# Slot-update products in three split passes, with one raw buffer for the context rows and the last stage's second weights loaded in that stage

**Trace summary.** How to read it: one execution, slowest core, us unless ns; L and a number is a source line. 1 busy time by engine, 2 the same in 40 slices (tenths; PEclk the granted TensorE clock), 3 DMA queues, 4 the chain that set the end, 5 groups by cost and what they waited for, 6 DMA issues and landing times. The chain is left out here.

```text
span 999.9 us, 22829 instructions
## 1 busy us (share of the span) xinstructions
PE 931.0 (93%) x7535; PEld 784.5 (78%) x7535; DVE 730.7 (73%) x2201; ACT 518.5 (52%) x1498; POOL 465.3 (47%) x640
## 2 busy tenths in 40 slices
PE   3999999999999999988999999999999995499997
PEld 3788888888888788976888898998988983266664
DVE  3889999999998675875566777777776677544552
ACT  1888888888888677644333434333444324012111
POOL 8677776777675468764022222122312212345432
PEclk9999999999999899998999999999999995699999
DMA  9301001000100112328100013400000007411110
GB/s 265 106 25 31 20 19 37 20 19 20 36 3 3 42 53 77 93 57 256 34 1 1 1 30 96 124 7 13 19 1 1 1 1 265 141 36 41 38 35 7
DMA packets 39540, 51.90 MB, mean 52 GB/s; under 512 B 6027, under 2 KB 35488, under 8 KB 39426
## 3 DMA queue, kind: packets, MB, share of 16 engines
q1 hardware_dynamic: 37410, 45.82, 14.7%
q0 software_dynamic: 2016, 4.64, 1.7%
HBM read 46.74 MB, written 4.62 MB: 51 GB/s over the span
## 5 line engine op out<-in xcount | busy, mean ns | idle before, releaser
L626 ACT ACTIVATE cx<-cT,nmax 112x375 f32<-112x375 f32 x256 | 153.3, 601 | 10.8 <-DVE nmax L822 8.4
L814 DVE CUSTOM_DVE_ANT_0 cT<-ps,maskf 112x375 f32<-112x375 f32 x256 | 128.1, 542 | 8.1 <-PE ps L341 7.3
L2061 POOL TENSOR_TENSOR tr<-hT,wihT 128x448 f32<-128x448 f32 x24 | 27.6, 1149 | 217.3 <-ACT wihT L1745 217.3
L354 PE MATMUL pt<-ident,cx 112*125 112x112 f32 x768 | 123.0, 284 | 3.2 <-ACT cx L626 1.5
L354 PEld LDWEIGHTS pt<-ident,cx 112*125 112x125 f32 x768 | 100.9, 188 | 26.5 <-issue 17.1
L1718 ACT ACTIVATE e<-pc,nb,kr 125x112 f32<-125x112 f32 x144 | 62.0, 442 | 53.4 <-DVE nb L1828 53.4
L2242 PE MATMUL e_ph<-e_up,e_xT 128*128 x168 | 80.8, 606 | 1.7 <-DVE e_xT L2464 1.7
L2340 ACT ACTIVATE e_th<-e_ph 128x512 f32<-128x512 f32 x21 | 12.5, 597 | 112.4 <-PE e_ph L2242 112.4
L1588 PEld LDWEIGHTS pc<-qT,cT 128*125 128x125 f32 x576 | 68.2, 189 | 3.3 <-ACT e L1718 1.2
L940 DVE SCALAR_TENSOR_TENSOR x_ext<-ps,gates,x_ext 112x256 f32<-112x256 f32 x128 | 52.8, 477 | 24.6 <-PE ps L516 24.4
L1599 PE MATMUL pu<-cx,e 125*112 125x257 f32 x288 | 69.7, 382 | 0.4
(11 more groups left out here) (347 smaller groups left out, 2738.7 us busy)
## 6 DMA issues: line engine op xcount, KB each, us to landing
e_up<-in_up_dram SPq DMA_DIRECT2D x8, 1024.0 KB, 14.0
ctxT<-in_ctxT_dram SPq DMA_DIRECT2D x16, 375.0 KB, 3.1
cx<-in_ctx_dram SPq DMA_DIRECT2D x48, 125.0 KB
cT<-in_ctxT_dram SPq DMA_DIRECT2D x16, 375.0 KB
rows<-in_ctx_dram SPq DMA_DIRECT2D x12, 375.0 KB
down<-in_down_dram SPq DMA_DIRECT2D x8, 512.0 KB, 7.0
down<-in_w_dram SPq DMA_DIRECT2D x2, 1024.0 KB, 11.9
x_rows<-x_ext SPq DMA_DIRECT2D x4, 455.0 KB, 3.4
```

Of the source, the lines that this page charges most:

```text
L354: m = pe.transpose(pt[:KP, j % 2, kt * S:(kt + 1) * S], ex[:, i % RING, kt * KP:(kt + 1) * KP], ident[:S, :S])
L626: act.activation(ex[:, i % RING, :], sm[:, i % RING, :], ACT.Exp, bias=nmax[par][:, i % H:i % H + 1], accum_out=esum[par][:, h:h + 1]).the ...
L814: dve.tensor_tensor_reduce(sm[:, i % RING, :], ps[:S, j, 0:KEYS], maskf[par][:], 1.0, -3.4028234e38, ALU.mult, ALU.max, mx[par][:, i % H:i ...
```

**Timings so far.**

| what | before |
|---|---|
| median of 3 runs | 1001.05 us (1000.88 to 1002.46) |
| the profiled execution | 1001.69 us, span 999.9 us |
| TensorE busy | 931.0 us, 93% |
| VectorE, ScalarE, GpSimd busy | 730.7, 518.5, 465.3 us |
| 640 to 680 us: TensorE, VectorE, ScalarE, GpSimd busy | 40.00, 29.88, 17.18, 8.13 us |
| 480 to 800 us, granted TensorE clock | 1.00 in each stretch of 40 us |
| slot updates (L1599), 480 to 835 us | 264 TensorE instructions, busy 64.0 us |
| loads of `up`, last stage | from about 834 to 857 us at 400 to 424 GB/s |

**Reference program.**

```python
def _L1_xattn_ref(slots, P, Wq, Wk, Wv, gru_wih, gru_whh, gru_bih, gru_bhh, slot_norm_w, input_norm_w):
    Pn = rmsnorm(P, input_norm_w)
    k_proj = Pn @ Wk.T
    v_proj = Pn @ Wv.T
    for _ in range(NUM_ITERS):
        sn = rmsnorm(slots, slot_norm_w)
        q_proj = sn @ Wq.T
        scores = jnp.einsum('bkd,bmd->bkm', q_proj, k_proj) * SCALE
        attn = jax.nn.softmax(scores, axis=-2)
        attn = attn / (jnp.sum(attn, axis=-1, keepdims=True) + EPS)
        updates = jnp.einsum('bkm,bmd->bkd', attn, v_proj)
        slots = gru_cell(updates, slots, gru_wih, gru_whh, gru_bih, gru_bhh)
    return slots

def _L1_ffn_ref(x, scale, centroids, up_w, down_w):
    xn = _rms_norm(x, scale)
    ids = jnp.argmin(_dist2(xn, centroids), axis=-1)
    for e in range(N_EXPERTS):
        h = jnp.einsum('bsd,dh->bsh', xn, up_w[e])
        a, g = jnp.split(h, 2, axis=-1)
        y = jnp.einsum('bsh,hd->bsd', a * jax.nn.silu(g), down_w[e])
        out = jnp.where((ids == e)[..., None], y, out)
    return out + x
```

**Modification.** Each slot update becomes three groups of fp32r products, 9 instructions instead of 6: high shares by high rows, high shares by low rows, low shares by high rows. Rows get one column more (258, the last one zero). The rounding copies (`shares_high`, `context_high`) go to ScalarE and the subtractions (`shares_low`, `context_low`) to GpSimd; shares are split in every unit, rows once for each group. The rows now land in one raw buffer, whose next load waits for the split of the last; the shares pass through three buffers instead of four. The orders of TensorE, ScalarE, VectorE and GpSimd within a period are written anew, and the gate's wait for the updates moves behind its products with the hidden state. The second weights of the large experts are no longer loaded in `phase_3` but in the last stage, queued behind the first weights, and the first product with them waits for all of them. Some buffers share memory.

```diff
@@ -1397,12 +1397,12 @@
     UNITS = NG * ROUNDS
     HB = 3
     passes = ((0, 0), (0, 1), (1, 0))
-    C_IN = 16 * (KT + 1) * GB
-
-    ones = sb("ones3", [P, P])
+
+    ones, small = in_row[:, 0:P], in_row[:KP, P:P + 4 * GB * KT].rearrange("p (k i t) -> p k i t", k=4, i=GB)
     mhalf = sb("mhalf3", [P, 1])
     rsq, row_ms = t["rsq"], sb("row_ms", [KP, GB * KT])
-    cx = [t["cx0"], sb("cx1", [KP, GB, KT, D + 1])]
+    raw = t["cx0"]
+    cs = [[sb(f"cx_{part}{p}", [KP, GB, KT, D + 2], F32R) for part in ("hi", "lo")] for p in range(2)]
     cT = [t["cT0"], sb("cT1", [P, GB, DC, KEYS])]
     hT = [sb(f"hT{g}", [P, DC, GN]) for g in range(HB)]
     hs = [[sb(f"h_{part}{g}", [P, DC, GN], F32R) for part in ("hi", "lo")] for g in range(2)]
@@ -1410,25 +1410,28 @@
     kr = [sb(f"kr{g}", [KP, GB * KT]) for g in range(2)]
     st, mv, tmp = sb("st3", [S, GB, 6]), sb("mv3", [S, 2, GB, 2]), sb("tmp3", [S, 4, GB])
     both, share = sb("both3", [S, 2, GB, 2]), sb("share3", [S, GB])
-    hsq = sb("hsq", [P, DC, GN])
     ms, rinv = sb("ms", [S, GB]), sb("rinv", [S, GB])
-    qT = sb("qT3", [P, DC, GN])
-    nm, nb = sb("nm3", [KP, GB, KT]), sb("nb3", [KP, GB, KT])
-    e = sb("e3", [KP, GB, KT, S])
-    es, er = sb("es3", [KP, GB, KT]), sb("er3", [KP, GB, KT])
-    uk, un = sb("uk", [S, 2, 2]), sb("un", [S, 2, D])
+    qT = hsq = sb("qT3", [P, DC, GN])
+    nm, nb, es, er = (small[:, k] for k in range(4))
+    e = [wv[:KP].rearrange("p c d -> p (c d)")[:, 0:KT * S].rearrange("p (t s) -> p t s", t=KT)]
+    e += [sb(f"e3_{q}", [KP, KT, S])[:] for q in range(2)]
+    ER = len(e)
+    es_hi, es_lo = (sb(f"e_{part}", [KP, 2, KT, S], F32R) for part in ("hi", "lo"))
+    uk, un = sb("uk", [S, 2, 2]), whh[:S, :, GN:GN + D]
     tr, tz = sb("tr", [P, DC, GN]), sb("tz", [P, DC, GN])
 
     hh, nn = whh[:, :, 0:GN], wih[:, :, 0:GN]
     df = tr
     spread = wq[:].rearrange("p c d -> p (c d)")[:, 0:GN]
     diag = wk[:].rearrange("p c d -> p (c d)")[:S, 0:GN]
-    sl = wv[:S]
+    sl = wih[:S, :, GN:GN + D]
 
     pq, pg, pc, pu = (psum(n, [P, 2, 512]) for n in ("pq", "pg", "pc", "pu"))
 
     made = sem("made")
     c_in = [t["c_in0"].sem, sem("c_in1")]
+    eh_up, el_up, ch_up, cl_up = sem("eh_up"), sem("el_up"), sem("ch_up"), sem("cl_up")
+    COLUMNS_IN = (16 * (KT + 1) * GB, 16 * GB, 16 * (KT + 2) * GB, 32 * GB)
     pq_pe, pg_pe, s_pe, u_pe, x_pe = sem("pq_pe"), sem("pg_pe"), sem("s_pe"), sem("u_pe"), sem("x_pe")
     sl_up, rc_up, ex_up = sem("sl_up"), sem("rc_up"), sem("ex_up")
     hi_up, sq_up, tr_up, tz_up, nn_up = sem("hi_up"), sem("sq_up"), sem("tr_up"), sem("tz_up"), sem("nn_up")
...
@@ -1506,21 +1509,26 @@
 
     @block.sync
     def _(sp):
-        def load(g):
+        def columns(g):
             for i in range(GB):
-                for kt in range(KT):
-                    sp.dma_start(cx[g % 2][:, i, kt, 0:D], a["ctx"][g * GB + i, kt * KP:(kt + 1) * KP, :]).then_inc(c_in[g % 2], 16)
                 sp.dma_start(cT[g % 2][:, i], a["ctxT"][g * GB + i].rearrange("(c p) m -> p c m", p=P)).then_inc(c_in[g % 2], 16)
 
-        load(1)
+        def rows(g):
+            for i in range(GB):
+                sp.wait_ge(ch_up, GB * (g - 1) + i + 1)
+                sp.wait_ge(cl_up, GB * (g - 1) + i + 1)
+                sp.dma_start(raw[:, i, :, 0:D], a["ctx"][g * GB + i].rearrange("(t p) d -> p t d", p=KP)).then_inc(s_in, 16)
+
+        columns(1)
         sp.dma_start(scale[:], a["scale"].to_broadcast([P, D])).then_inc(s_in, 16)
         sp.wait_ge(made, 3)
         sp.dma_start(cT1[:, :, 0:E1], a["centT"].rearrange("(c p) e -> p c e", p=P)).then_inc(s_in, 16)
-        for x in range(E1):
-            sp.dma_start(t["down"][:, x], a["down"][x].rearrange("(c p) n -> p c n", p=P)).then_inc(t["down_in"].sem, 16)
+        rows(1)
+        rows(2)
         for g in range(2, NG):
-            sp.wait_ge(u_pe, GB * (last_unit(g - 2) + 1))
-            load(g)
+            sp.wait_ge(s_pe, GB * (last_unit(g - 2) + 1))
+            columns(g)
+        rows(3)
         for g in range(NG):
             sp.wait_ge(rt_up, LATE + 3 * (g + 1))
             sp.dma_start(t["x_rows"][g * GB * S:(g + 1) * GB * S, :].rearrange("(b s) d -> s b d", b=GB),
...
@@ -1580,7 +1588,7 @@
             if i == 0:
                 pe.wait_ge(q_up, DC * (n + 1))
                 if round_of(n) == 0:
-                    pe.wait_ge(c_in[n % 2], C_IN * (group(n) // 2 + 1))
+                    pe.wait_ge(c_in[n % 2], COLUMNS_IN[group(n)])
             if GB * n + i >= 2:
                 pe.wait_ge(ex_up, GB * n + i - 1)
             for kt in range(KT):
@@ -1592,11 +1600,22 @@
         def update(n, i):
             if not is_unit(n):
                 return
-            pe.wait_ge(em_up, GB * n + i + 1)
-            if GB * n + i >= 2:
-                pe.wait_ge(xl_up, GB * n + i - 1)
+            k, first = GB * n + i, round_of(n) == 0
+            hi, lo = cs[n % 2]
+            pe.wait_ge(eh_up, k + 1)
+            if k >= 2:
+                pe.wait_ge(xl_up, k - 1)
+            if first:
+                pe.wait_ge(ch_up, GB * group(n) + i + 1)
             for kt in range(KT):
-                m = pe.matmul(pu[:S, i % 2, 0:D + 1], e[:, i, kt, :], cx[n % 2][:, i, kt, :], start=(kt == 0), stop=(kt == KT - 1))
+                pe.matmul(pu[:S, i % 2, 0:D + 2], es_hi[:, k % 2, kt, :], hi[:, i, kt, :], start=(kt == 0), stop=False)
+            if first:
+                pe.wait_ge(cl_up, GB * group(n) + i + 1)
+            for kt in range(KT):
+                pe.matmul(pu[:S, i % 2, 0:D + 2], es_hi[:, k % 2, kt, :], lo[:, i, kt, :], start=False, stop=False)
+            pe.wait_ge(el_up, k + 1)
+            for kt in range(KT):
+                m = pe.matmul(pu[:S, i % 2, 0:D + 2], es_lo[:, k % 2, kt, :], hi[:, i, kt, :], start=False, stop=(kt == KT - 1))
             m.then_inc(u_pe, 1)
 
         def turn_u(n, i):
...
@@ -1616,12 +1635,12 @@
                 pe.wait_ge(*pg_free(*before[0]))
             if kind != "xn":
                 pe.wait_ge(lo_up, DC * (n + 1))
-            if kind != "hn":
-                pe.wait_ge(xl_up, GB * (n + 1))
             col = {"r": 0, "z": D, "hn": 2 * D, "xn": 2 * D}[kind] + o * P
             pairs = ([(wh, hs[n % 2])] if kind != "xn" else []) + ([(wg, us[n % 2])] if kind != "hn" else [])
             terms = [(w[x], s[y], c) for w, s in pairs for c in range(DC) for x, y in passes]
             for j, (w, s, c) in enumerate(terms):
+                if kind != "hn" and j == len(terms) - DC * len(passes):
+                    pe.wait_ge(xl_up, GB * (n + 1))
                 m = pe.matmul(out, w[:, c, col:col + P], s[:, c, :], start=(j == 0), stop=(j == len(terms) - 1))
             m.then_inc(pg_pe, 1)
 
@@ -1639,6 +1658,7 @@
         pe.wait_ge(made, 3)
         for n in PERIODS:
             gate(n - 1, "hn", 1)
+            turn_u(n - 1, 3)
             sums(n)
             gate(n - 1, "r", 0)
             gate(n - 1, "r", 1)
@@ -1651,20 +1671,19 @@
             scores(n, 1)
             gate(n - 1, "z", 0)
             scores(n, 2)
+            gate(n - 1, "xn", 1)
             update(n, 0)
             scores(n, 3)
-            gate(n - 1, "xn", 1)
             update(n, 1)
             turn_u(n, 0)
             gate(n - 1, "z", 1)
             turn_u(n, 1)
             slots(n + 1, 1)
             update(n, 2)
+            gate(n, "hn", 0)
             update(n, 3)
-            gate(n, "hn", 0)
             finish(n - 1, 0)
             turn_u(n, 2)
-            turn_u(n, 3)
             finish(n - 1, 1)
 
     @block.scalar
...
@@ -1711,14 +1731,40 @@
         def exps(n, i):
             if not is_unit(n):
                 return
-            act.wait_ge(nb_up, GB * n + i + 1)
-            if n:
-                act.wait_ge(u_pe, GB * (n - 1) + i + 1)
+            k = GB * n + i
+            act.wait_ge(nb_up, k + 1)
+            if k >= ER:
+                act.wait_ge(eh_up, k - ER + 1)
+                act.wait_ge(el_up, k - ER + 1)
             for kt in range(KT):
-                m = act.activation(e[:, i, kt, :], pc[:KP, i % 2, kt * S:(kt + 1) * S], ACT.Exp,
+                m = act.activation(e[k % ER][:, kt, :], pc[:KP, i % 2, kt * S:(kt + 1) * S], ACT.Exp,
                                    scale=kr[n % 2][:, i * KT + kt:i * KT + kt + 1], bias=nb[:, i, kt:kt + 1],
                                    accum_out=es[:, i, kt:kt + 1])
             m.then_inc(ex_up, 1)
+
+        def shares_high(n, i):
+            if not is_unit(n):
+                return
+            k = GB * n + i
+            act.wait_ge(em_up, k + 1)
+            if k >= 2:
+                act.wait_ge(u_pe, k - 1)
+            act.activation(es_hi[:, k % 2], e[k % ER], ACT.Copy).then_inc(eh_up, 1)
+
+        def context_high(n, i):
+            if not is_first(n):
+                return
+            g = group(n)
+            if i == 0:
+                act.wait_ge(km_up, g + 1)
+                if g == 0:
```

(159 more changed lines are left out.)

**Predicted.** The prediction took TensorE to bound the slot stage: 8.5 us saved on updates, 3 us given back in units and stalls and 2.5 us in the last stage, -3 us in sum. It forecast 997.5 us, between 990 and 1005.

**Outcome.** The edit cost 2.7% of the run time.

The changed kernel takes 1028.26 us (median of 4 runs, 1027.15 to 1028.32) where the kernel before takes 1000.96 us on the same chip: a ratio of 1.0266, 95% interval 1.0254 to 1.0279. The forecast was 997.5 us. The profiled execution has a span of 1026.5 us, 26.6 us longer.

A forecast was written before the change was run, and what follows sets the result against it.

The forecast's parts named there:

- The limit before the change: Between 480 and 800 us TensorE is the limit; its savings come off the end if other engines' work arrives in time.
- What an update saves: Slot updates: nine fp32r products take 1.13 us instead of 1.31, saving 0.18 us in each of 48, 8.5 us.
- What the first and last units give back: Slot stage: unhidden latency in the first unit, the last one and small stalls between cost 3 us.
- The last stage: 4.2 MB more of weights, 10.3 us at 409 GB/s, land across the first gather of rows; costs 2.5 us.
- The way to the other side: Shares late for TensorE, 0.7 us more in 12 units, gather losing 3 us more: about 1009 us; slower had chance 0.22.
- The sum: Whole kernel: -8.5 + 3 + 2.5 = -3 us, with 997.5 us predicted.

**Why the prediction was wrong.**

The main cause of the 27 us is the split of the context rows at the change from the first two groups of batches to the last two. It made two periods of the slot stage 40.66 and 40.89 us long instead of 30.85 and 30.81, 19.9 us together. (A period runs from the product that spreads one unit's roots to that of the next unit; there are eleven.) With its copies and subtractions cut to 4 of 257 columns and the last load of rows left out, the periods were 30.59 and 30.62 us and the kernel stood at 1.0055 of the one before, instead of 1.0266. With the subtractions alone cut the periods were 34.56 and 38.70 us, 8.3 us less together; with the copies cut as well 30.63 and 36.62, another 6.0 less; leaving out the last load took 6.0 more. That is 0.4 us more than the 19.9, as those periods end 0.4 us shorter than in the kernel before. The three overlap, so each holds for this order of cutting only, and single readings of these periods differ by up to 1.5 us between runs with the same slot stage.

The rest is 2.0 us in the period of unit 1, 0.5 us in the other eight together, 4.8 us behind the last of these periods, and 0.6 us less ahead of the first.

**The limit before the change.** That TensorE bounds the slot stage was right: it was busy for 40 of 40 us. The condition that the prediction added, that new work on the others has to arrive in time, is the one that failed.

**What an update saves.** Forecast: nine fp32r products take 1.13 us instead of 1.31, 0.18 us saved for each of 48 updates, 8.5 us off the end. Measured: 1.09 us, 0.22 saved where an update stands alone. The price was right. With the changes of kind around them, the updates hold 4.50 to 4.55 us of most ordinary periods instead of 5.13 to 5.26. But of the 8.5 us nothing reached the end; that term failed too. This is the place, in the changed kernel:

```profile
559.53 0.92 POOL L2109 TENSOR_TENSOR e_lo<-e,e_hi 125x336 fp32r<-125x336 f32 x1 [1.53 <-ACT e_hi L1752]
...
563.85 0.92 POOL L2109 TENSOR_TENSOR e_lo<-xwv,e_hi 125x336 fp32r<-125x336 f32 x1 [1.33 <-ACT e_hi L1752]
```

```profile
559.88 1.04 DVE L1978 SCALAR_TENSOR_TENSOR hT<-tz,wihT 128x448 f32<-128x448 f32 x1
...
564.40 0.86 DVE L1968 SCALAR_TENSOR_TENSOR tz<-tz,tr 128x448 f32<-128x448 f32 x1
...
565.29 0.63 DVE L1978 SCALAR_TENSOR_TENSOR hT<-tz,wihT 128x448 f32<-128x448 f32 x1
```

```profile
567.88 0.92 PE L1564 MATMUL pq<-in_w_row,qT 128*112 128x1 f32 x8 [0.71 <-POOL qT L2122]
```

The new state ends at 565.92 us, its squares and their sum follow, and TensorE waits 0.71 us for the sum. Before, that wait was not there. So TensorE's 0.6 us less work a period only became idle time: the eight periods other than those of units 1, 5 and 6 changed by +0.5 us together. A tanh of ScalarE taken earlier didn't shorten them. The trace shows two candidates on VectorE, and no run separates them. One is its new order, in which the blend stands behind the normalising of the third update. The other is GpSimd's new subtraction for the shares: the state of the first half and the blend of the second took 0.62 us each before and take 1.04 and 0.86 us here, and each ends 0.5 us behind such a subtraction. That is 0.66 us more on VectorE, which stands idle nowhere between the two, about as much as TensorE waits. The blend in the kernel before:

```profile
562.38 0.62 DVE L1913 SCALAR_TENSOR_TENSOR tz<-tz,tr 128x448 f32<-128x448 f32 x1
```

**What the first and last units give back.** Forecast: 3 us for these and all small stalls. The prediction priced the split of rows in the first unit only. This is the term that failed: the slot stage grew by 22.4 us where the sum had it shrink by 5.5. The split of groups three and four stands in full periods, and it was never in the sum. It costs there in three ways.

First, in ScalarE's order the rounding copies of the rows stand ahead of two tanhs and of the copy that frees TensorE's bank for the queries:

```profile
603.73 3.05 ACT L1767 ACTIVATE cx_hi<-cx 125x771 fp32r<-125x771 f32 x4 [6.10 <-POOL cx L2092]
...
607.21 0.53 ACT L1729 ACTIVATE xwq<-pq 128x448 f32<-128x448 f32 x1
```

```profile
607.79 0.47 PE L1581 MATMUL pq<-h_hi,wqk_hi 128*128 128x448 f32 x1 [1.87 <-ACT xwq L1729]
```

ScalarE idled for 6.10 us, not for lack of work but for a 0.20 us write of GpSimd into the raw rows, which stood behind the roots and the low parts of the state. Then it copied for 3 us, and TensorE stood still for 1.87 us.

Second, VectorE's blend and new state, the last two steps of the recurrent cell, which have two inputs in SBUF, were held up beside GpSimd's subtractions for the low parts of the rows:

```profile
631.12 3.71 POOL L2100 TENSOR_TENSOR cx_lo<-cx,cx_hi 125x771 fp32r<-125x771 f32 x2
```

```profile
631.24 2.10 DVE L1968 SCALAR_TENSOR_TENSOR tz<-tz,tr 128x448 f32<-128x448 f32 x1 [0.50 <-ACT tz L1783]
633.37 1.94 DVE L1978 SCALAR_TENSOR_TENSOR hT<-tz,wihT 128x448 f32<-128x448 f32 x1
```

```profile
635.46 0.91 PE L1655 MATMUL pq<-ident,hT 128*112 128x128 f32 x4 [3.53 <-DVE hT L1978]
```

Blend and new state take 0.62 us each in the trace where GpSimd is quiet. Here each ends 0.4 to 0.5 us after one of GpSimd's two subtractions of 1.85 us, as if it had only begun when that was done. TensorE waited 3.53 us. With the subtractions cut to 4 columns both took 0.63 us again. The Trainium skill says under SBUF — State Buffer, section SBUF: two separate sides, that VectorE and GpSimd share one pair of ports as an exclusive lock: a VectorE operation with two inputs in SBUF and a GpSimd operation that reads SBUF block each other for a whole instruction. The trace agrees, with these 2.10 and 1.94 us. An input from PSUM was not held off in the same trace: the maxima of the scores took 0.51 us at 615.12 in the middle of such subtractions (615.02 to 618.75), as they do elsewhere.

Third, ScalarE's copies of the fourth group wait for rows that land late:

```profile
634.00:635.40 1.40, 0.00 (x0) 0.00 (x0) 1.38 (x2) 0.00 (x0) 1.40 (x2) 1.00 0.34 113
635.40:637.00 1.60, 1.54 (x9) 1.57 (x10) 1.47 (x4) 0.00 (x0) 1.60 (x2) 0.58 0.34 114
637.00:640.00 3.00, 3.00 (x14) 2.71 (x13) 0.79 (x3) 0.00 (x0) 0.67 (x3) 0.66 0.36 119
```

```profile
648.99 0.50 PE L1581 MATMUL pq<-h_hi,wqk_hi 128*128 128x448 f32 x1 [2.42 <-ACT xwq L1729]
```

With one raw buffer these rows can only be loaded when the third group's are split, and in the queue their loads stand behind those of the key columns, so the first was issued at 626.23 us. The four, 375 KB each, run at 0.34 of the 16 DMA engines and 113 GB/s, by which 1.5 MB take 13.6 us. The last split of the third group ends at 634.83 us, but the share is 0.34 from 631 us on, before and behind that point, so what set the end was this rate and the start behind the columns. The copies begin at 644.93 us, and TensorE waits 2.42 us up to 648.99. With both splits cut but the load in place, that period was 36.62 us; with the load left out too, 30.62. The Trainium skill says under DMA: Bandwidth & Descriptors, section Why a DMA increments its semaphore by 16 and not by 1, that a load from SP runs on the largest number of engines up to 16 that divides the slowest dimension of both its patterns. For the 125 partitions here that is 5, or 0.31 of 16, and the measured 0.34 is near it.

On top of the large holes comes the clock. TensorE's granted clock was 1.00 in these periods before, the 2.4 GHz level, and is 0.92 on average now; after the hole that ends at 648.99 us fp32r products start 0.37 us apart instead of 0.20, which is the 1.2 GHz level, for almost 4 us. Of the 10.1 us by which that period grew and the 9.8 of the one before it, 6.9 and 6.7 are idle time, and 3.2 in each are more busy time of TensorE, whose own work had shrunk: that is the lower clock.

**The last stage.** Forecast: 2.5 us from second weights that land across the first gather. Measured: the gather took 6.22 us instead of 3.16, 3.1 us more on the chain. The overlap was right and its size nearly so. Behind the periods of the slot stage the kernel lost 4.8 us in all, though: another 1.1 us stand ahead of the list of rows and 0.6 behind the first expert product, and no run shows their cause. With the same loads held back until that gather had landed it took 3.12 us, but TensorE then waited 5.2 us for the weights and the time didn't fall (1.0292 of the kernel before). The rate in the sum was off: these weights moved at 348 to 351 GB/s, not the 409 of the first ones.

**The way to the other side.** The prediction named it as shares that come late for TensorE, 0.7 us in each of 12 units, and put it at 1009 us. The sign was right, the place wrong. TensorE waited for shares in four of the eleven periods only, for 0.4 to 1.3 us; the waits in the two long ones, 1.3 and 1.1 us, were gone when the subtractions of the rows were cut. All the work left in but the row splits of groups three and four moved elsewhere gave 14.3 us back (1.0123 instead of 1.0266), so the main loss was neither the amount of work nor late shares. That TensorE waits about 0.7 us in each ordinary period, too, is a coincidence in size: that wait is for the new state.

**The sum.** -8.5 + 3 + 2.5 is -3 us, which gives 998 us from the 1001.05 measured before; the forecast was put half a us lower without a reason.

**What to carry to other kernels.**

Work that is done once per group doesn't amortise by being rare: an engine that takes its instructions in order stops everything behind it, so price such work in the period in which it stands, and ask what is queued behind its wait. An engine that is 20% busy, as GpSimd was, isn't free when its instructions hold off those of another engine that has a chain to finish. And a limit with 100% busy time says what a cut is worth only down to the next chain; here 0.6 us less work on TensorE in a period of 30 came back as a wait of 0.7.

**What the runs showed of the hardware.**

Two operations of VectorE of 0.62 us took 2.10 and 1.94 us beside one subtraction of GpSimd each: each seemed to wait for the end of a whole instruction of GpSimd, 1.85 us. Beside the shorter subtractions of 0.92 us the same two kinds of operation took 1.04 and 0.86 us. Whether more and shorter ones would do less harm in all was not tried. A wait of a few microseconds on TensorE costs more than itself: 6.7 us of idle time came with 3.2 us more busy time at the lower clock in a period in which TensorE's own work had shrunk. And rows of 1 KB over 125 partitions moved at 113 GB/s, while rows of 1 KB over 128 partitions, the second weights, moved at 348 to 351.
